# Two transformer layers on eight cores: the third block of layer 0's output projection is put ahead of layer 1's first keys

**Profile.** How to read it: one execution, slowest core, us unless ns; L and a number is a source line. 1 busy time by engine, 2 the same in 40 slices (tenths; PEclk the granted TensorE clock), 3 DMA queues, 4 the chain that set the end, 5 groups by cost and what they waited for, 6 DMA issues and landing times.

```text
span 1482.3 us, 25771 instructions; the slowest of 8 cores (1477.2 to 1482.3 us)
## 1 busy us (share of the span) xinstructions
PE 1424.3 (96%) x9080; PEld 661.8 (45%) x9080; DVE 702.2 (47%) x1226; ACT 614.1 (41%) x849; POOL 218.2 (15%) x303
## 2 busy tenths in 40 slices
PE   5999999999999999999999999989999999999998
PEld 3644444444444444444444444434444444444443
DVE  5445546556334465465552222547511422556655
ACT  3523444444444544444544443446442033533330
POOL 0101010010110101110101110052300000533230
PEclk9999999999999999999999999999999999999999
DMA  8644555555456655555546566673303001032222
GB/s 202 133 98 86 106 118 104 108 113 104 101 124 126 122 109 111 106 110 110 112 87 107 91 117 161 171 247 132 123 1 57 0 1 57 8 84 73 69 83 84
DMA packets 73099, 150.32 MB, mean 101 GB/s; under 512 B 9224, under 2 KB 17672, under 8 KB 71568
## 3 DMA queue, kind: packets, MB, share of 16 engines
q0 software_dynamic: 28016, 54.54, 24.8%
q1 hardware_dynamic: 43952, 90.97, 19.1%
q10 hardware_dynamic: 1008, 3.18, 0.8%
HBM read 178.01 MB, written 25.17 MB: 137 GB/s over the span
## 4 chain that ended last, share of the span: by engine, by line
PE 90%; ACT 4%; DVE 3%; issue 2%; DMA 0%; DVEq 0%; ACTq 0%
PE PS L776 22%; PE PS L786 11%; PE PS L710 8%; PE PS L1010 7%; PE PS L980 7%; PE PS L830 5%; PE PS L918 4%; PE PS L689 4%; PE PS L953 4%; PE PS L963 4%; PE PS L990 4%; PE PS L847 3%; PE PS L907 3%; PE PS L756 2%; ACT ET L1391 2%
## 5 line engine op out<-in xcount | busy, mean ns | idle before, releaser
L1391 ACT ACTIVATE ET<-PS,negB 128x1024 bf16<-128x1024 f32 (+1 forms) x320 | 311.9, 1027 | 259.9 <-PE PS L830 259.4
L776 PE MATMUL PS<-XN,WR 128*128 128x512 bf16 x1536 | 357.5, 379 | 5.1 <-DVE H L1106 3.0
L776 PEld LDWEIGHTS PS<-XN,WR 128*128 128x128 bf16 x1536 | 138.8, 98 | 180.5 <-issue 34.7
L786 PE MATMUL PS<-H,WR 128*128 128x512 bf16 x768 | 181.5, 383 | 7.5 <-DVE GT L1113 4.2
L1380 ACT ACTIVATE TH<-PS 128x512 f32<-128x512 f32 x128 | 76.4, 598 | 197.1 <-PE PS L776 126.2
L710 PE MATMUL PS<-XN,WR 128*128 128x512 bf16 x512 | 120.2, 379 | 4.4 <-DVE QK L1064 1.9
L1102 DVE SCALAR_TENSOR_TENSOR PB<-TH,PS 128x512 bf16<-128x512 f32 x96 | 66.0, 688 | 113.4 <-ACT TH L1380 112.3
L1010 PE MATMUL PS<-ET,VO 128*128 128x512 bf16 x512 | 114.7, 379 | 1.3 <-DVE FT L1299 1.3
L786 PEld LDWEIGHTS PS<-H,WR 128*128 128x128 bf16 x768 | 69.9, 98 | 97.3 <-issue 25.9
L847 PEld LDWEIGHTS PS<-VX,ET 128*128 128x128 bf16 x2176 | 86.7, 97 | 37.0 <-issue 1.6
L1106 DVE SCALAR_TENSOR_TENSOR H<-PS,PB 128x512 bf16<-128x512 f32 x96 | 66.2, 690 | 60.9 <-PE PS L776 60.8
(11 more groups left out here) (129 smaller groups left out, 1594.9 us busy)
## 6 DMA issues: line engine op xcount, KB each, us to landing
WLAND<-WselT SPq DMA_DIRECT2D x128, 256.0 KB, 3.4
WR<-wgb POOLq DMA_DIRECT2D x48, 256.0 KB, 4.0
WR<-wub POOLq DMA_DIRECT2D x48, 256.0 KB, 4.1
WR<-wdb POOLq DMA_DIRECT2D x48, 256.0 KB, 5.6
XL<-x SPq DMA_DIRECT2D x16, 512.0 KB, 6.9
X<-x1park SPq DMA_DIRECT2D x32, 256.0 KB, 3.5
outT<-X SPq DMA_DIRECT2D x32, 256.0 KB, 2.2
gpark<-GT SPq DMA_DIRECT2D x32, 128.0 KB, 4.0
```

The source lines that it names most:

```text
L776: mm = t.matmul(FB(n), W[:, k, :], XN[:, k, ds(hf * 1024 + b * 512, 512)], start=(k == 0), stop=(k == EC - 1))
L786: mm = t.matmul(FB(n), W[:, k, :], H[:, hc, ts(b, 512)], start=(hc == 0), stop=(hc == HCH - 1))
L1391: s.activation(ET[:, g % 2, a, :, c0:512], PS3[:, 2 * a:2 * a + 2, c0:512], AF.Exp, bias=negB[:, 2 * hp + a:2 * hp + a + 1], scale=0.125). ...
```

**Old kernel.**

| what | value |
|---|---|
| median of 3 runs | 1484.54 us (1480.68 to 1753.61) |
| profiled execution: span of the slowest core | 1482.3 us |
| spans of the 8 cores | 1477.2 to 1482.3 us |
| TensorE (PE) busy | 1424.3 us, 96% |
| VectorE (DVE) busy | 702.2 us, 47% |
| ScalarE (ACT) busy | 614.1 us, 41% |
| GpSimd (POOL) busy | 218.2 us, 15% |
| share of TensorE in the chain that ended last | 90% |

**Reference program.**

```python
    x = L0_attn_x
    # --- layer 0 (recurrent) ---
    xn = _layernorm(x, axis=-1)
    s = _L0_attn_ref(xn, ...)          # 16 heads, rope, causal softmax, y @ Wo + bo
    g = _silu(_L0_ffn_ref(xn, ...))    # quantised gate, up and down weights
    x = x + s * g
    # --- layer 1 (recurrent) ---
    xn = _layernorm(x, axis=-1)
    s = _L1_attn_ref(xn, ...)          # one head of width 1024:
        # q, k, v = x @ W + b; scores = exp(-(|q|^2 + |k|^2 - 2 q.k)); softmax(scores) @ v @ Wo + bo
    g = _silu(_L1_ffn_ref(xn, ...))    # eight adapters, weighted and summed
    x = x + s * g
    return x
```

**Change tried.** The order of units becomes d0 d1 d2 k0 d3 k1 k2 k3 in place of d0 d1 k0 d2 d3 k1 k2 k3. VectorE's list follows: the scalings of block 0 are spread over units 14 to 17 (they were at 13 to 15 and behind them), the variance of block 1 comes at unit 19, its scalings behind unit 23, the variance of block 2 behind those, and its scalings beside the units of block 3. ScalarE's list follows too: 24 units of copies, with block 1's moments and roots at unit 17, then block 0's keys with block 2's moments and roots, then the copies of block 3. SyncE and GpSimd are as before.

```diff
     DK_ORDER = []
-    for what, n in (("d", 0), ("d", 1), ("k", 0), ("d", 2), ("d", 3), ("k", 1), ("k", 2),
+    for what, n in (("d", 0), ("d", 1), ("d", 2), ("k", 0), ("d", 3), ("k", 1), ("k", 2),
                     ("k", 3)):
         DK_ORDER += [(what, n * EC + oc) for oc in range(EC)]
...
         gated(0)
-        for r in range(1, 16):
+        for r in range(1, 24):
             if r == 11:
                 variance(0)
+            if r == 19:
+                variance(1)
             gated(r)
             residual(r - 1)
             if r == 7:
                 turned_output(HP, 3)
-            if r >= 13:
-                scale(0, 2 * (r - 13))
-                scale(0, 2 * (r - 13) + 1)
-        scale(0, 6)
-        scale(0, 7)
-        residual(15)
-        variance(1)
-        for oc in range(4):
+            if 14 <= r < 18:
+                scale(0, 2 * (r - 14))
+                scale(0, 2 * (r - 14) + 1)
+        residual(23)
+        for oc in range(EC):
             scale(1, oc)
-        gated(16)
-        for r in range(17, 32):
-            if r == 27:
-                variance(2)
+        variance(2)
+        gated(24)
+        for r in range(25, 32):
             gated(r)
             residual(r - 1)
-            if r < 21:
-                scale(1, r - 13)
-            if r >= 29:
-                scale(2, r - 29)
+            scale(2, r - 25)
         residual(31)
-        for oc in range(3, EC):
-            scale(2, oc)
+        scale(2, 7)
         variance(3)
...
-        for r in range(16):
+        for r in range(24):
             copies(r)
             if r == 9:
                 moments(0)
                 roots(0)
+            if r == 17:
+                moments(1)
+                roots(1)
         for u in range(8):
             keys(u)
             if u == 3:
-                moments(1)
+                moments(2)
             if u == 4:
-                roots(1)
-        for r in range(16, 32):
+                roots(2)
+        for r in range(24, 32):
             copies(r)
-            if r == 25:
-                moments(2)
-                roots(2)
         for u in range(8, 32):
             keys(u)
```

**Forecast.** TensorE, busy 96% of the span, was taken to set the end. Halt 3.74 + slow clock 1.68 = 5.4 us; 1484.5 - 5.4 = 1479.1 us, put at 1478.5 us for the lower profiled span, range 1474.0 to 1484.0 us.

**Outcome.** The kernel needs nearly the same time, 0.25% less.

| | before | after |
|---|---|---|
| median | 1483.4 us | 1478.85 us |
| runs | 11 | 11 |
| ratio after / before | | 0.9975, 95% interval 0.9965 to 0.9984 |
| spans of the 8 cores, profiled execution | 1477.2 to 1482.3 us | 1470.9 to 1476.2 us |
| first projection unit to first squares of the keys, 8 cores, profiled execution | 119.59 to 121.50, median 121.23 us | 116.48 to 116.80, median 116.68 us |

A forecast was written before the change was run, and what follows sets the result against it.

The forecast's parts named there:

- 3.74 us of halt: TensorE's standstill in front of the first keys, waiting for the normalised block; claimed to be removed by the new order.
- 1.68 us of slow clock: Granted clock of 0.66 and 0.50 in two 2 us stretches from 980 us, behind the 3.74 us halt; claimed to go.
- The term that was off: Block 1's norm inside block 2's projection units: a 0.81 us halt, offset by the third norm moving behind the keys; no net change.
- The rival to the other side: Late VectorE stretches block 1's norm halt to 3 to 4 us, with slow spell and late block 2 gate or input; about 1486 us; no separate chance.
- The late input: Block 2's gate or input landing late, within the rival; the main forecast had about 3 us margin before the first residual.
- the second spell: Slow clock behind the 3.74 us halt before the first keys; forecast to go, worth 1.68 us.

**Why the prediction held, and where one term was off.**

**The cause of the gain.** The old order let TensorE run into layer 1's first keys before VectorE had normalised the block that they read: it stood still for 3.74 to 4.04 us there, and behind that halt the granted clock fell to half of full speed for a few microseconds. The new order puts 17 us of output projection in between, and the halt is gone on all eight cores. That this made the gain was shown from both sides. With the old order kept and only the first keys fed with data that was ready, the stretch from the first projection unit to the first key squares fell from 121.23 to 115.62 us at the median core and the whole to 0.9967 of the kernel before. With the new order kept and a halt of 6.73 us put in front of the keys, the stretch grew from 116.68 to 126.06 us and the whole was 1.003 of the kernel before. The order by itself gave nothing: with its one new delay taken out as well (VectorE's scalings of block 0 put one unit earlier), the new order had a stretch of 115.62 us, the same as the old order without its halt.

**The sum.** Forecast were 3.74 us of halt and 1.68 us of slow clock, 5.4 us together. The old order without the halt gave back 5.61 us at the median core, so this part of the sum was sized well. The change itself gave 4.55 us in the stretch, which is 5.61 us less the 1.06 us of the term below, and 3.7 us (2.4 to 5.2) by the whole time. That the forecast of 1478.5 us met 1478.85 us so closely was partly luck: it started from a median of 1484.54 us, 1.1 us above the 1483.4 us of more runs, and took off 6.0 us (the 5.4 us, and 0.6 us because the profiled span lay below that median), where the median fell by 4.55 us. The two errors nearly cancelled.

**The term that was off.** The prediction held that block 1's layer norm, moved among the projection units of block 2 (units 16 to 23, each one 128x512 piece of the projection), would cost TensorE a halt of 0.81 us, as block 2's norm had among units of the old order, and so leave the sum alone. It cost 1.69 to 1.99 us, 0.9 to 1.2 us more. The prediction had named the reason, VectorE late by the interleaved scalings, but only as the way to a worse outcome. Each unit from 14 to 17 now asks VectorE for a gate, a residual and two scalings, which start 2.45 us apart in the trace of after (the gates of units 16, 17 and 18 start at 976.71, 979.16 and 981.61 us), while TensorE delivers a unit every 2.16 us. VectorE started unit 18 1.07 us behind its end on the slowest core, where it takes 0.19 us when it is on time, and passed that delay of 0.88 us on to block 1's norm; the halt grew by 0.89 us. With the scalings moved one unit earlier, into a gap of 3.85 us that VectorE had in front of unit 14, unit 18 was taken up 0.19 us behind its end, the halt was 0.81 us on all cores and the stretch 1.06 us shorter. So 0.81 us would have been right for a VectorE on time; I took the other norm's halt over without counting what VectorE had to do ahead of this one.

**The rival to the other side.** It was a halt of 3 to 4 us at block 1's norm, with another slow spell and late input for block 2, about 1486 us. Of its halt, less than half came: 0.9 to 1.2 us on top of 0.81 us, where it had 2.2 to 3.2 us. The slow spell came on one core of eight. The late input did not come: three quarters of block 2's input landed by about 977 us, and the first residual that reads them started at 979.82 us, behind other work of VectorE.

**The clock.** Behind the 3.74 to 4.04 us halt the clock fell on all eight cores of before; behind the new halt of 1.69 to 1.99 us it fell on one of eight. Counted over the eight cores, this stretch had 15 slow spells before and 8 after, so the second spell went with the long halt, as forecast. What a spell is worth shows on one core of before, whose clock had stayed whole behind its first halt, of 2.08 us: its stretch was 119.59 us, against 121.20 to 121.50 us on the other seven, 1.6 to 1.9 us less. It shows again on one core each of two experiments, the old order with keys that need not wait and the new order with earlier scalings: without a spell the stretch was 113.72 us, against 115.62 us at the median, 1.90 us less. The Trainium skill, "TensorE: Matmul & The Clock Gate", section "What's actually happening", says that a gate sets the matmul clock by how busy the engine has been lately, at 1.2 or 2.4 GHz. The traces agree: in this stretch the granted clock goes between 1.00 and 0.50, and each fall lies at a halt.

**What to carry to other kernels.**

Where one engine carries the chain, look for its halts, not its share: here 96% busy hid 6.6 us of halts, and the longest could be filled with work that was ready and had to be done anyway. When work is moved into such a stretch, add up what the helping engine must do for each unit there and compare it with the pace at which units arrive; a helper that falls behind by 0.3 us a unit for four units showed up here as a halt of the main engine that was 0.9 to 1.2 us longer, and the cure may be only to start one unit earlier, in a gap that the helper already has. Price a halt of several microseconds with the slow clock behind it: the halts of 3.74 to 4.04 us cost 5.6 us at the median core, those of 6.73 us cost 9.4 us.

**What the runs showed of the hardware that I had not expected.**

Whether the clock falls behind a short halt is not set by its length alone. In the five kernels' profiles, 40 traces of a core, the first halt is 2.08 or 2.09 us each time: the clock fell behind it in 35 and stayed whole in 5. Sixteen of these traces (the new order, and the new order with a halt put back) have a second halt of 1.69 to 2.00 us some 20 us later. The clock fell behind that one in two, and these two are among the five whose first halt had left it whole. For one of them, core 3 of after, the windows at the second halt show 0.78 and 0.50:

```profile
984.00:986.00 2.00, 1.80 (x7) 0.81 (x8) 1.27 (x3) 1.79 (x5) 2.00 (x3) 0.78 0.84 307
986.00:988.00 2.00, 2.00 (x7) 0.62 (x5) 0.07 (x1) 0.56 (x2) 2.00 (x3) 0.50 0.91 385
```

Behind 0.80 or 0.81 us it never fell (24 traces), behind 3.74 us and more always (16 traces). The Trainium skill, "TensorE: Matmul & The Clock Gate", section "What's actually happening", says that the gate's window runs freely and does not start with the kernel, so that the moment of a change depends on where in the window the matmuls land. The two outcomes of one halt of 2.08 us fit that, but no run here shows the window itself.

Where the clock fell behind a halt of up to 4.04 us, the slow spell was worth the same each time, and behind 6.73 us twice that. Added up over windows of 0.5 us, the granted clock lost 1.70 or 1.71 us of full speed in each of the 45 slow spells at halts of 1.98 to 4.04 us, and 3.41 or 3.42 us in each of the eight at a halt of 6.73 us. What is lost while TensorE still stands costs nothing. On the slowest core with the 6.73 us halt that is 0.7 us, which leaves the 2.7 us found above where 1.7 us were expected.

The halt of 2.08 or 2.09 us behind the first norm holds a load of ScalarE's tables that block 1's norm in after does not have:

```profile
964.01 1.28 ACT L1426 ACT_TABLE_LOAD   x1 [0.88 <-DVE VAR L1222]
```

Its 1.28 us equals the difference between 2.09 us there and the 0.81 us that a norm cost with VectorE on time, which suggests that the load makes it, but does not show it. That the halt and its slow spell would shrink with this load taken earlier was not tried.
